# Graph layer with experts: one-bank products in four places, and a group's first one-hot row ahead of the wait for its sum

## The chip, the cores and the metric

The kernel runs on one core of a Trainium2 chip. The metric is the time of one execution on the device in microseconds (us), as a median of runs.

## The reference

A layer norm, two hypergraph convolutions over 12,500 nodes of 256 features and 200,000 weighted edges, and a dense mixture of eight experts. The edges are sorted by destination, and low nodes have far more of them than high ones. What matters here is the aggregation of each convolution:

```python
h = jax.nn.relu(x @ w1 + b1)
msg = ew[:, None] * h[src]
agg = jax.ops.segment_sum(msg, dst, num_segments=x.shape[0])
h = agg @ w2 + b2
...
src = jax.random.randint(key2, (200000,), 0, 12500)
dst = (12500 * jax.random.uniform(key3, (200000,)) ** 2.0).astype(jnp.int32)   # sorted afterwards
```

## The kernel before

Edges are handled in groups of four tiles of 128. For the later groups GpSimd gathers the source rows of each tile from HBM, and TensorE multiplies them by one-hots that VectorE makes (`onehots`); VectorE then adds a group's sum to `agg`. The low groups, whose destinations lie within 3 to 7 nodes, are not gathered: for each of their tiles a "hot" product of a one-hot of the source's lane (`LO`, by ScalarE) with one of its block and destination (`HW`, by VectorE in `hot_rows`, three buffers) adds up a small dense matrix (`hot_add`), which is stored in sheets (`front`), loaded again and multiplied with all of `h` in units spread behind the groups. The first aggregation makes the sheets with windows of 6 and 7 first, whose products take two PSUM banks, and then those with windows of 3 to 5, whose products take one (`hot_shape`); the second makes one sheet, with windows of 7. All this is interleaved: behind the products of gathered group q TensorE does the hot products of that group and some units, and VectorE the group's sum, then hot rows and hot additions, then additions of finished sheets (`seg_add`). `pX` is two pairs of banks of PSUM; a hot product takes pair t % 2, so it waits for the addition two tiles back.

Of the kernel before, what the change touches and what calls it, by code (L numbers as in the profile page):

```python
def build(nc, a, out):
# [8 lines left out]
    P = 128  # L10
# [5 lines left out]
    CH = TPC * P  # L16
# [22 lines left out]
    for i, (w, runs) in enumerate(SHEETS):  # L39
        count = sum(m for m, n, win in runs)  # L40
# [45 lines left out]
    def sem(name):  # L86
        return top.enter_context(nc.semaphore(name))
# [4 lines left out]
    def ps(ctx, name, shape):  # L92
        return ctx.enter_context(nc.psum_tensor(name, shape, fp32))
# [35 lines left out]
    with top:  # L129
# [581 lines left out]
        NHOT = [GT * len(gs) for gs in HOT_G]  # L711

        def hot(layer, t):

            f, j = HOT_G[layer][t // GT], t % GT
            n, w, win = SEGS[seg_of[f]]
            return f, j, SEG_SEQ[layer].index(seg_of[f]), w, win

        def hot_shape(win):

            count = 1 if NB * win <= CH else 2
            x = NB * win // count
            return count, x, x + x % 2
# [6 lines left out]
        def hot_behind(layer, q):  # L730
            return [t for t, at in enumerate(hot_q[layer]) if at == q]

        def seg_end(layer, n):

            return GT * sum(SEGS[k][0] for k in SEG_SEQ[layer][:n + 1])
# [58 lines left out]
        for layer in range(2):  # L794
            at = []
            for k in ADD_SEQ[layer]:
                i, j = SEG_AT[k]
# [4 lines left out]
        def adds_behind(layer, q):  # L802
            return [n for n, at in enumerate(seg_at[layer]) if at == q]
# [8 lines left out]
        for layer in range(2):  # L812
            n_q, gap = NQL[layer], CHUNK_GAP[layer]
            free = [max(ready[c] - FGL[layer], 0) if c >= FRONT_C[layer] else max(seg_at[layer]) + 2 for c in range(NCH)]
# [10 lines left out]
        hot_m, hot_p, hot_a = sem("hot_m"), sem("hot_p"), sem("hot_a")  # L825
# [17 lines left out]
        def chunks_behind(layer, q):  # L843

            return [n for n, at in enumerate(order_q[layer]) if at == q and q < NQL[layer] - 1]

        def aggregate(layer):
# [3 lines left out]
            with ExitStack() as s:  # L851
# [17 lines left out]
                LO = [AH[1], AL]  # L869
                HW = [AH[0][:, :, :].rearrange("p k n -> p (k n)")[:, 0:WIN_W]] + [  # L870
                    sb(s, f"hw{layer}_{i}", [P, WIN_W], f32r)[:, :] for i in range(2)]
                RH = len(HW)
# [13 lines left out]
                pX = [ps(s, f"px{layer}_{i}", [P, 2 * CH]) for i in range(2)]  # L886
# [2 lines left out]
                banks += [pX[1][:, i * CH:(i + 1) * CH] for i in range(2)]  # L889
                pS = [v[:, 0:KC * P].rearrange("p (k n) -> p k n", k=KC) for v in banks]  # L890
                bank_of = [q % 2 if q <= hot_q[layer][-1] else q % 4 for q in range(NQL[layer])]
                E0, S0, B0, C0 = layer * NQL[0], layer * len(ADD_SEQ[0]), layer * NFL[0], layer * NCH

                H0, HG0, M0 = layer * NHOT[0], layer * len(HOT_G[0]), layer * len(SEG_SEQ[0])
# [3 lines left out]
                t = f"x{layer}"  # L898
# [28 lines left out]
                with nc.Block() as block:  # L927
# [74 lines left out]
                    def _(g):  # L1002
                        def hot_products(t):

                            f, j, m, w, win = hot(layer, t)
                            n = t // GT
                            g.wait_ge(hot_m, H0 + t + 1)
                            if j == 0:
                                g.wait_ge(hot_l, HG0 + n + 1)
                            if t >= 2:  # L1010
                                g.wait_ge(hot_a, H0 + t - 1)
                            count, x, wide = hot_shape(win)
                            for h in range(2):
                                for i in range(count):
                                    ins = g.matmul(pX[t % 2][:, i * CH:i * CH + wide], LO[n % 2][:, h, j * P:(j + 1) * P],  # L1015
                                                   HW[t % RH][:, i * x:i * x + wide], start=h == 0, stop=h == 1)
                            ins.then_inc(hot_p, 1)

# [32 lines left out]
                        for q in range(NQ):  # L1051
# [5 lines left out]
                            for k in range(KC):  # L1057
                                for t in tiles_of[q]:
                                    if k == 0:
                                        g.wait_ge(ga[t % R], gathered_value(layer, t))  # L1060
                                    ins = g.matmul(pS[bank_of[q]][:, k, :], G[t % R][:, k * P:(k + 1) * P], OH[t % RO][:, :],  # L1061
                                                   start=t == tiles_of[q][0], stop=t == tiles_of[q][-1])
# [136 lines left out]
                    def _(g):  # L1199
# [10 lines left out]
                        def hot_rows(t):  # L1210
                            f, j, m, w, win = hot(layer, t)
                            if t >= RH:
                                g.wait_ge(hot_p, H0 + t - RH + 1)
                            c = j * FG + f
                            count, x, wide = hot_shape(win)
                            x = (count - 1) * x + wide
                            g.tensor_scalar(HW[t % RH][:, 0:x], steps[:, 0:x], key_col[:, c:c + 1], None,
                                            ALU.is_equal).then_inc(hot_m, 1)

                        def hot_add(t):  # L1220
                            f, j, m, w, win = hot(layer, t)
                            at, slot = hot_slot[layer][t]
                            if slot == 0:
                                n = sum(x == at for x, i in hot_slot[layer])
                                at -= GT * HOT_G[layer][0] if layer else 0
                                g.load(hot_regs[0:n], window_row[0:1, at:at + n])
                            at = g.snap(hot_regs[slot], min_val=0, max_val=w - win)
                            count, x, _ = hot_shape(win)
                            v = A[m % 2][:, 0:NB * w].rearrange("p (i h c) -> p i h c", i=count, c=w)[:, :, :, bass.ds(at, win)]
                            x = pX[t % 2][:, 0:count * CH].rearrange("p (i x) -> p i x", i=count)[:, :, 0:x]  # L1230
                            x = x.rearrange("p i (h c) -> p i h c", c=win)
                            if count == 1:
                                v, x = v[:, 0, :, :], x[:, 0, :, :]
                            if m == 0 and t == 0 or seg_end(layer, m - 1) == t:
                                g.wait_ge(hot_z, M0 + m + 1)
                            g.wait_ge(hot_p, H0 + t + 1)
                            if t >= 1:
                                g.wait_ge(hot_a, H0 + t)
                            g.tensor_tensor(v, v, x, ALU.add).then_inc(hot_a, 1)  # L1239
# [54 lines left out]
                        for q in range(NQ):  # L1294
                            if q + AG < NQ:
                                onehots(q + AG)
                            if q % BATCH == 0:
                                k = min(BATCH, NQ - q)
                                g.load(regs[0:k], base_row[0:1, FGL[layer] + q:FGL[layer] + q + k])
                            base = g.snap(regs[q % BATCH], min_val=0, max_val=N - 1)  # L1300
                            win = agg[:, :, bass.ds(base, P)]
                            g.wait_ge(g_mm, E0 + q + 1)
                            if q >= 1:
                                g.wait_ge(g_add, E0 + q)
                            if q >= 1 and (added := sum(len(adds_behind(layer, x)) for x in range(q))):
                                g.wait_ge(f_add, S0 + added)
                            if q == ZERO_Q[layer]:
                                g.wait_ge(agg_set, UPPER_SET[layer])
                            if q == 0:
                                g.wait_ge(window_in, 16 * (layer + 1))  # L1310
                                if layer == 0:
                                    g.wait_ge(agg_set, LOWER_SET)
                            g.tensor_tensor(win, win, pS[bank_of[q]][:, :, 0:P], ALU.add).then_inc(g_add, 1)  # L1313
                            for t in hot_behind(layer, q):
                                if t + RH - 1 < NHOT[layer]:
                                    hot_rows(t + RH - 1)
                                hot_add(t)
                            if adds_behind(layer, q):
                                g.wait_ge(g_add, E0 + q + 1)
                                for n in adds_behind(layer, q):  # L1320
                                    seg_add(n)
                            for n in chunks_behind(layer, q - 1):
                                halves_then_statistics(n)
# [779 lines left out]

        first_layer()
        aggregate(0)
        second_layer()
        aggregate(1)
        edges.close()

# [34 lines left out]
```

## Time and profile before

| | value |
|---|---|
| time, median of 3 runs | 4968.48 us (4968.08 to 4973.92) |
| profiled execution: its time, its span | 4970.73 us, 4968.9 us |
| mean granted TensorE clock of it | 0.958 |
| TensorE matmul busy | 4528.2 us (91%) |
| VectorE busy | 2745.7 us (55%) |
| GpSimd busy | 2251.9 us (45%) |

The stages of the span, from the view of busy time by windows (columns: window, its length, busy time and instructions of each engine, granted TensorE clock, DMA share, GB/s):

```profile
750.00:1000.00 250.00, 238.46 (x1405) 196.31 (x1405) 184.09 (x540) 172.05 (x451) 189.43 (x198) 0.99 0.76 247
1000.00:1250.00 250.00, 216.72 (x1228) 184.37 (x1227) 165.93 (x440) 137.39 (x311) 182.50 (x189) 0.92 0.81 259
1250.00:1500.00 250.00, 250.00 (x1230) 172.85 (x1228) 102.88 (x284) 28.62 (x29) 189.04 (x189) 1.00 0.63 216
```

The columns of engines are TensorE matmul, TensorE weight load, VectorE, ScalarE and GpSimd. The first aggregation runs from about 168 to 1610 us, the second from about 1700 to 3120 us, and the experts fill the rest. Gathers, from the page (line, engine, operation, out<-in, count | busy us, mean ns | idle before, releaser):

```profile
L977 POOL DMA_INDIRECT wst<-h,src_col x1104 | 1070.5, 970 | 343.9 <-issue 327.0
L977 POOL DMA_INDIRECT f_xr<-h,src_col x550 | 533.2, 970 | 172.4 <-issue 163.0
L977 POOL DMA_INDIRECT f_u<-h,src_col x544 | 527.3, 969 | 168.0 <-issue 161.2
L1239 DVE TENSOR_TENSOR agg<-agg,px 128x686 f32 (+4 forms) x480 | 325.8, 679 | 146.9 <-PE px L1015 74.5
```

### The profile page before, as it was taken

What the parts mean: (1) busy time and instruction counts of PE and PEld (TensorE: products, weight loads), DVE (VectorE), ACT (ScalarE), POOL (GpSimd) and SP (SyncE); (2) the same over time, 40 slices, a digit from 0 to 9 for tenths busy, and PEclk for the clock granted to TensorE, in tenths of its full rate; (3) what the DMA queues carried; (4) which work ended last, traced back from release to release, by engine and by line L of the source; (5) the groups of instructions that cost most, each with busy time, mean ns of one, the idle gap of its engine ahead of it and who ended that gap; (6) DMA issues with size and microseconds to landing.
All of it is one profiled execution on the core that took longest, in us unless ns stands there. A gap on an engine that the chain in (4) does not pass through costs nothing. (4 is left out here: it accounts for less than half of the span.)

```text
span 4968.9 us, 71651 instructions
## 1 busy us (share of the span) xinstructions
PE 4528.2 (91%) x25891; PEld 3793.1 (76%) x25891; DVE 2745.7 (55%) x6577; ACT 2327.8 (47%) x3935; POOL 2251.9 (45%) x2403
## 2 busy tenths in 40 slices
PE   7779999997999688998889988499999999999999
PEld 6678877786666677667766677388888888888888
DVE  7677777776344763333333333566656655665665
ACT  5755567664111740000000000577777777777776
POOL 1577777777777377777777777400000000000000
PEclk9889999998999899999999998799999999999999
DMA  5579987787664297666766675200000000000000
GB/s 162 172 212 323 318 283 242 251 290 228 214 213 158 95 282 256 218 222 226 241 226 214 219 240 188 94 22 26 26 18 22 26 26 15 26 26 18 22 21 11
DMA packets 538312, 757.01 MB, mean 152 GB/s; under 512 B 166119, under 2 KB 429010, under 8 KB 531557
## 3 DMA queue, kind: packets, MB, share of 16 engines
q1 hardware_dynamic: 223728, 361.62, 20.7%
q0 software_dynamic: 107056, 290.75, 18.5%
q10 hardware_dynamic: 207173, 100.03, 7.3%
q8 instruction: 209, 3.42, 0.3%
q14 instruction: 146, 1.20, 0.1%
HBM read 614.57 MB, written 137.63 MB: 151 GB/s over the span
## 5 line engine op out<-in xcount | busy, mean ns | idle before, releaser
L977 POOL DMA_INDIRECT wst<-h,src_col x1104 | 1070.5, 970 | 343.9 <-issue 327.0
L1029 PE MATMUL pf<-work 128*128 128x288 f32 (+3 forms) x3528 | 1166.8, 467 | 30.1 <-DMA work<-front 29.9
L1029 PEld LDWEIGHTS pf<-work 128*128 128x128 f32 x3528 | 639.3, 193 | 299.8 <-issue 204.5
L1947 DVE TENSOR_TENSOR f_hl<-f_hf,f_hh 128x1024 fp32r<-128x1024 f32 (+1 forms) x400 | 479.7, 1199 | 692.4 <-ACT f_hf L1822 691.7
L1815 ACT ACTIVATE f_hh<-f_p,f_sh,f_sc 128x512 fp32r<-128x512 f32 (+1 forms) x800 | 571.0, 767 | 423.1 <-PE f_p L2043 421.6
L1174 ACT ACTIVATE ah<-agg 128x1024 fp32r<-128x1024 f32 (+1 forms) x50 | 51.8, 1037 | 1519.4 <-DVE agg L1313 1518.7
L1061 PEld LDWEIGHTS ps<-oh,wst 128*128 128x128 f32 x4416 | 577.1, 203 | 198.1 <-DMA wst<-h,src_col 117.0
L1061 PE MATMUL ps<-oh,wst 128*128 128x128 f32 x4416 | 605.5, 290 | 128.2 <-DMA wst<-h,src_col 126.0
L1206 DVE TENSOR_SCALAR oh<-lane,rel_col,ew_col 128x128 f32<-128x128 f32 x2198 | 618.4, 362 | 0.0
L977 POOL DMA_INDIRECT f_xr<-h,src_col x550 | 533.2, 970 | 172.4 <-issue 163.0
L977 POOL DMA_INDIRECT f_u<-h,src_col x544 | 527.3, 969 | 168.0 <-issue 161.2
L1822 ACT ACTIVATE f_hf<-f_p,f_sh,f_sc 128x512 f32<-128x512 f32 (+1 forms) x800 | 571.9, 774 | 0.0
L1313 DVE TENSOR_TENSOR agg<-agg,ps 128x256 f32 x386 | 162.0, 420 | 683.0 <-PE ps L1061 658.8
L1239 DVE TENSOR_TENSOR agg<-agg,px 128x686 f32 (+4 forms) x480 | 325.8, 679 | 146.9 <-PE px L1015 74.5
L1313 DVE TENSOR_TENSOR agg<-agg,px 128x256 f32 x164 | 69.1, 421 | 525.6 <-PE px L1061 525.4
L1959 DVE SCALAR_TENSOR_TENSOR f_x<-f_p,f_gate,f_x 128x256 f32<-128x256 f32 x784 | 324.2, 475 | 3.3 <-PE f_p L2100 3.3
L2100 PE MATMUL f_p<-Wo_hi,f_hh 128*128 128x256 f32 (+1 forms) x1568 | 315.2, 283 | 1.9 <-DVE f_x L1959 1.9
L2100 PE MATMUL f_p<-Wo_lo,f_hh 128*128 128x256 f32 (+1 forms) x1568 | 314.8, 282 | 0.0
L2100 PE MATMUL f_p<-Wo_hi,f_hl 128*128 128x256 f32 (+1 forms) x1568 | 314.4, 282 | 0.0
L2100 PEld LDWEIGHTS f_p<-Wo_hi,f_hh 128*128 128x128 f32 (+1 forms) x1568 | 253.0, 189 | 20.6 <-issue 4.4
L2043 PE MATMUL f_p<-f_hh,W_hi 128*128 128x512 f32 (+1 forms) x800 | 255.3, 400 | 1.3 <-ACT f_hf L1822 1.3
L2043 PE MATMUL f_p<-f_yh,W_hi 128*128 128x512 f32 (+1 forms) x800 | 247.8, 391 | 3.9 <-DVE f_yl L1898 2.4
(275 smaller groups left out, 7413.6 us busy)
## 6 DMA issues: line engine op xcount, KB each, us to landing
work<-h SPq DMA_DIRECT2D x216, 512.0 KB
work<-front SPq DMA_DIRECT2D x100, 576.0 KB
work<-front SPq DMA_DIRECT2D x50, 1024.0 KB
front<-agg ACTq DMA_DIRECT2D x37, 1200.0 KB, 11.3
work<-front SPq DMA_DIRECT2D x50, 816.0 KB
front<-agg ACTq DMA_DIRECT2D x25, 1600.0 KB, 9.0
wst<-h,src_col POOLq DMA_INDIRECT x1104
a_x<-in_x SPq DMA_DIRECT2D x24, 512.0 KB, 4.7
```

The source lines that it names most:

```text
L977: g.indirect_dma_start(G[t % R], None, h_dram[layer], bass.IndirectOffsetOnAxis(ap=src_col[:, col:col + 1], axis=0)).then_inc(ga[t % R], 16)
L1029: ins = g.matmul(pF[:, k, 0:count * w].rearrange("p (s c) -> p s c", c=w), HB[a % 2][0:r, n, k * P:(k + 1) * P], x, start=b == 0, stop=b = ...
L1061: ins = g.matmul(pS[bank_of[q]][:, k, :], G[t % R][:, k * P:(k + 1) * P], OH[t % RO][:, :], start=t == tiles_of[q][0], stop=t == tiles_of[ ...
L1206: ins = g.tensor_scalar(OH[t % RO][:, :], lane[:, :], rel_col[:, col:col + 1], ew_col[:, col:col + 1], ALU.is_equal, ALU.mult)
L1239: g.tensor_tensor(v, v, x, ALU.add).then_inc(hot_a, 1)
L1313: g.tensor_tensor(win, win, pS[bank_of[q]][:, :, 0:P], ALU.add).then_inc(g_add, 1)
L1815: ins = g.activation(hhi[l][q % 2][:, m, 0:nn], p[:, m, 0:nn], ACT.Relu, bias=shift[l][:, col], scale=scale[l][:, col])
L1822: ins = g.activation(hf[l][:, m, 0:nn], p[:, m, 0:nn], ACT.Relu, bias=shift[l][:, col], scale=scale[l][:, col])
L1947: g.tensor_tensor(hlo[l][q % 2][:, :, 0:nn], hf[l][:, :, 0:nn], hhi[l][q % 2][:, :, 0:nn].bitcast(fp32), ALU.subtract).then_inc(f_lo[l], 1)
L1959: ins = g.scalar_tensor_tensor(X1[0:r, j, :], p3[0:r, j, :], gate[c % 2][0:r, j, e:e + 1], X1[0:r, j, :], ALU.mult, ALU.add)
L2043: ins = g.matmul(o[:, m, 0:nn], ww[:, k, m * P:(m + 1) * P], xx[:, k, 0:nn], start=i == 0 and k == 0, stop=i == 2 and k == KC - 1)
L2100: ins = g.matmul(p3[0:r, j, :], x[:, k, j * P:j * P + r], w[:, k, :], start=n == 0 and k == 0, stop=n == 2 and k == KC - 1)
```

## The change

A tile whose product needs one bank takes one of four places (four banks) instead of one of two pairs, so that its product waits for the addition four tiles back. At the change-over from two-bank to one-bank tiles the first ones wait for all that stand in their way. Besides, VectorE makes the first hot row that belongs behind a group's sum before it waits for that sum's products, and not after the sum; the others stay where they were. The count of hot row buffers (three) stays.

```diff
--- before.py
+++ after.py
@@ -889,6 +889,20 @@
                 banks += [pX[1][:, i * CH:(i + 1) * CH] for i in range(2)]
                 pS = [v[:, 0:KC * P].rearrange("p (k n) -> p k n", k=KC) for v in banks]
                 bank_of = [q % 2 if q <= hot_q[layer][-1] else q % 4 for q in range(NQL[layer])]
+
+                one_bank = [t for t in range(NHOT[layer]) if hot_shape(hot(layer, t)[4])[0] == 1]
+                hot_one = one_bank[0] if one_bank else NHOT[layer]
+                assert one_bank == list(range(hot_one, NHOT[layer]))
+
+                def hot_place(t):
+                    n = t - hot_one
+                    return pX[t % 2][:, :] if n < 0 else pX[n // 2 % 2][:, n % 2 * CH:(n % 2 + 1) * CH]
+
+                def hot_free(t):
+
+                    n = t - hot_one
+                    return max(t - 1, 0) if n < 0 else hot_one if n < 4 else t - 3
+
                 E0, S0, B0, C0 = layer * NQL[0], layer * len(ADD_SEQ[0]), layer * NFL[0], layer * NCH
 
                 H0, HG0, M0 = layer * NHOT[0], layer * len(HOT_G[0]), layer * len(SEG_SEQ[0])
@@ -1007,12 +1021,13 @@
                             g.wait_ge(hot_m, H0 + t + 1)
                             if j == 0:
                                 g.wait_ge(hot_l, HG0 + n + 1)
-                            if t >= 2:
-                                g.wait_ge(hot_a, H0 + t - 1)
+                            if (free := hot_free(t)):
+                                g.wait_ge(hot_a, H0 + free)
+                            place = hot_place(t)
                             count, x, wide = hot_shape(win)
                             for h in range(2):
                                 for i in range(count):
-                                    ins = g.matmul(pX[t % 2][:, i * CH:i * CH + wide], LO[n % 2][:, h, j * P:(j + 1) * P],
+                                    ins = g.matmul(place[:, i * CH:i * CH + wide], LO[n % 2][:, h, j * P:(j + 1) * P],
                                                    HW[t % RH][:, i * x:i * x + wide], start=h == 0, stop=h == 1)
                             ins.then_inc(hot_p, 1)
 
@@ -1227,7 +1242,7 @@
                             at = g.snap(hot_regs[slot], min_val=0, max_val=w - win)
                             count, x, _ = hot_shape(win)
                             v = A[m % 2][:, 0:NB * w].rearrange("p (i h c) -> p i h c", i=count, c=w)[:, :, :, bass.ds(at, win)]
-                            x = pX[t % 2][:, 0:count * CH].rearrange("p (i x) -> p i x", i=count)[:, :, 0:x]
+                            x = hot_place(t)[:, 0:count * CH].rearrange("p (i x) -> p i x", i=count)[:, :, 0:x]
                             x = x.rearrange("p i (h c) -> p i h c", c=win)
                             if count == 1:
                                 v, x = v[:, 0, :, :], x[:, 0, :, :]
@@ -1299,6 +1314,8 @@
                                 g.load(regs[0:k], base_row[0:1, FGL[layer] + q:FGL[layer] + q + k])
                             base = g.snap(regs[q % BATCH], min_val=0, max_val=N - 1)
                             win = agg[:, :, bass.ds(base, P)]
+                            if hot_behind(layer, q) and hot_behind(layer, q)[0] + RH - 1 < NHOT[layer]:
+                                hot_rows(hot_behind(layer, q)[0] + RH - 1)
                             g.wait_ge(g_mm, E0 + q + 1)
                             if q >= 1:
                                 g.wait_ge(g_add, E0 + q)
@@ -1312,7 +1329,7 @@
                                     g.wait_ge(agg_set, LOWER_SET)
                             g.tensor_tensor(win, win, pS[bank_of[q]][:, :, 0:P], ALU.add).then_inc(g_add, 1)
                             for t in hot_behind(layer, q):
-                                if t + RH - 1 < NHOT[layer]:
+                                if t > hot_behind(layer, q)[0] and t + RH - 1 < NHOT[layer]:
                                     hot_rows(t + RH - 1)
                                 hot_add(t)
                             if adds_behind(layer, q):
```

## Rows read from the trace of the kernel before

**Rows 1.** What ended GpSimd's idle time ahead of gathers, L977: us, times

```profile
  PE ps L1061: 23.8, 35
  PE px L1061: 9.3, 25
```

**Rows 2.** Waits of 700 to 1215 us: us in total, times, longest us

```profile
PE px L1015 <- DVE agg L1239: 19.1, 10, 6.7
PEld px L1015 <- DVE hw L1217: 18.1, 5, 7.0
...
POOL wst L977 <- PE ps L1061: 6.4, 7, 3.2
POOL f_xr L977 <- PE ps L1061: 4.3, 1, 4.3
```

**Rows 3.** Timeline, longest stall of 908 to 924 us: start, length [idle before]

```profile
919.89 0.42 DVE L1217 TENSOR_SCALAR hw<-agg,key_col 128x392 fp32r<-128x392 f32 x1
...
920.93 0.99 PE L1015 MATMUL px<-hw,ah 128*128 128x392 f32 x2 [6.72 <-DVE agg L1239]
```

## Prediction

> The change acts in the first aggregation, from about 700 us, about where the tiles with one-bank products begin, to 1215 us, when the last of them ends. What sets the pace there is GpSimd, which issues the 2198 gathers (944 to 946 ns each at the median, with a gap of 0.3 us that waits for nothing). Only a wait of that engine for TensorE can be won back: over both aggregations it waited 23.8 and 9.3 us for it [rows 1], and in the stretch that the change touches mainly 6.4 and 4.3 us [rows 2].
>
> The change takes a wait out of TensorE: a product of these tiles now needs the addition four tiles back instead of two. TensorE waited 19.1 us for such additions there [rows 2]. But the longest of those waits, 6.72 us, and the one for the one-hot row, 7.02 us, are the same moment: VectorE was late with additions of finished sheets and with the group's own one-hots, and made the hot row at 919.89, 0.42 us before the product could go [rows 3]. There are only three row buffers, so that row is still needed; it moves ahead of the sum (0.42 us), and the addition of 0.56 us behind it no longer counts. So such a stall loses about 1 us of 7. With some ten stalls in the stretch [rows 2], TensorE gains 5 to 10 us, and no engine's work changes. It has up to four groups of slack behind the gathers, so GpSimd feels about half: I expect 4 us, perhaps 1 of them in the stage after it, where TensorE is still full.
>
> Sum: 4968.5 - 4 = 4964.5 us. At best all of the waits for TensorE in the first aggregation go, some 20 us.
>
> The strongest way to the other side: the row ahead of the wait holds back the group's sum, by 0.42 us in each of about 100 groups where the sum was ready already, and a tenth of that reaches the gathers, 4 us, so 4972 us.
>
> I predict 4964.5 us, 8 times in 10 between 4955 and 4971. Faster by over 0.2%: 0.18; within 0.2%: 0.77; slower by over 0.2%: 0.05.

## The result

The change made the kernel slower: 4988.41 us (median of 9 runs, 4981.82 to 4994.16) against 4971.85 us for the kernel before beside it (9 runs, 4968.08 to 4974.11). The ratio is 1.0035, with a 95% interval of 1.0025 to 1.0045, so some 17 us. The profiled execution spans 4990.9 us against 4968.9.

The page after, busy time by engine and the groups that answer to those of the page before (line, engine, operation, out<-in, count | busy us, mean ns | idle before, releaser):

```profile
PE 4534.0 (91%) x25891; PEld 3794.0 (76%) x25891; DVE 2746.5 (55%) x6577; ACT 2329.6 (47%) x3935; POOL 2274.0 (46%) x2403
...
L991 POOL DMA_INDIRECT wst<-h,src_col x1104 | 1084.0, 982 | 342.4 <-issue 330.5
L991 POOL DMA_INDIRECT f_xr<-h,src_col x550 | 539.7, 981 | 172.6 <-issue 164.3
L991 POOL DMA_INDIRECT f_u<-h,src_col x544 | 529.5, 973 | 168.8 <-issue 161.0
L1254 DVE TENSOR_TENSOR agg<-agg,px 128x686 f32 (+4 forms) x480 | 326.9, 681 | 185.8 <-PE px L1030 120.6
```

VectorE is as busy as before (2746.5 against 2745.7 us), over as many instructions. But GpSimd is busy for 2274.0 us and not 2251.9, with the same 2198 gathers: 22 us more, the whole difference of the spans. Its idle time did not grow. What ended it ahead of gathers, us and times, where [rows 1] had 23.8 and 9.3:

```profile
  PE ps L1076: 21.2, 29
  PE px L1076: 6.8, 17
```

The waits of 700 to 1215 us that answer to [rows 2] (us, times, longest):

```profile
PEld px L1030 <- DVE hw L1232: 14.3, 7, 4.5
...
PE px L1030 <- DVE hw L1232: 11.5, 5, 4.3
...
POOL f_xr L991 <- PE ps L1076: 4.7, 2, 4.4
POOL wst L991 <- PE ps L1076: 3.7, 4, 1.3
```

The wait for an addition two tiles back (19.1 us) is gone, as the places meant, and TensorE waits 11.5 us for the row in its stead. Where the 22 us went is seen in the gathers' line by windows; before (L977) and then after (L991), stretch, its length, busy us and gathers, granted clock, DMA share, GB/s:

```profile
200.00:700.00 500.00, 380.23 (x394) 0.94 0.90 279
700.00:1200.00 500.00, 372.78 (x387) 0.98 0.78 252
```

```profile
200.00:700.00 500.00, 384.11 (x380) 0.95 0.88 273
700.00:1200.00 500.00, 373.67 (x386) 0.97 0.77 251
```

From 200 to 700 us, where nearly all tiles still have two-bank products and the four places do nothing, 380 gathers were issued and not 394. From 700 to 1200 us, where the places act, the pace is the same. One such gather on the timeline (start us, length us, engine, line):

```profile
328.27 0.95 POOL L991 DMA_INDIRECT f_xr<-h,src_col  x1 [0.31 <-issue]
328.44 1.10 DVE L1221 TENSOR_SCALAR oh<-lane,rel_col,ew_col 128x128 f32<-128x128 f32 x4
329.47 0.51 DVE L1232 TENSOR_SCALAR hw<-agg,key_col 128x588 fp32r<-128x588 f32 x1
329.52 1.27 POOL L991 DMA_INDIRECT f_xr<-h,src_col  x1 [0.30 <-issue]
329.90 0.40 DVE L1330 TENSOR_TENSOR agg<-agg,ps 128x256 f32 x1
```

The row that the change moved starts right behind the one-hots. The gather that starts 0.05 us after it takes 1.27 us and not 0.95: it ends 0.81 us after the row does (329.47 + 0.51 = 329.98; 329.52 + 1.27 = 330.79). Over both traces this comes out the same. An undisturbed gather takes 946 ns, the median before. If a hot row is running 124 ns after the gather's start, has run for 210 ns or more and has more than 14 ns left, the gather is longer by what is left of the row, within 14 ns: 84 of 85 such cases before, 88 of 90 after. There is a second such point 831 ns after the start, but for a row behind a sum or a hot addition it took a longer run: in the first 808 gathers before, rows that had run 200 to 350 ns there held 0 of 42, and those of 350 ns or more 27 of 30 (gathers that were longer for another reason left out, here and in later counts at this point).

With that rule each longer gather can be put down to the instruction that held it. Worked out so from the trace of every kernel of this study, for the first 808 gathers (those of the hot products in the first aggregation; us lost, and number of gathers, by what held them), with the time from the first of them to the 809th and GpSimd's waits for TensorE in it:

```
                                    first row   other rows  one-hots   longer, all  waits  808 gathers
before                               6.4 (50)    6.0 (44)   3.5 (59)      17.9      13.4     1038.1
the change                          16.3 (78)   11.2 (70)   4.1 (43)      35.7      12.6     1055.2
row ahead alone                     16.5 (84)    9.9 (66)   4.8 (49)      33.2      18.7     1058.6
four places alone                    6.7 (49)    5.8 (46)   4.0 (57)      18.1      14.4     1039.3
change, row by tensor_tensor        29.5 (98)   13.0 (100)  3.7 (57)      53.5       3.8     1064.1
change, tensor_tensor ahead of row   9.8 (52)   12.1 (87)   1.4 (28)      35.0       7.1     1048.8
change, row with a sum               0.0 (0)     7.2 (51)   3.5 (55)      12.4      15.5     1034.7
change, tensor_reduce ahead of row   8.1 (50)   13.7 (92)   3.2 (50)      26.4       9.1     1042.3
```

"First row" is the one that the change moves. The last column follows from the two before it, within 0.2 us: 17.8 us more of longer gathers less 0.8 us of waits is the 17.1 us of the change. The rest of its 22.0 us in the profiled executions: 1.9 us less before the first gather, 2.5 us more up to the second aggregation and 4.3 us more in it. The three parts do not add up to "longer, all": some 2 us are left in most kernels, 4.1 in the change, and 7.3 and 8.5 in the two with a tensor_tensor. In these two most of the rest is gathers that were held by one instruction right behind another, three of them for 1130 ns in the kernel with the tensor_tensor row; in the change five gathers fit no such chain.

Of the 17.8 us, 16.4 fell on the first 400 gathers, where the moved rows are longest (588 or 687 elements).

### The profile page after: what moved, and what is told of

It reads as the page before. It is cut to its first block and busy times, and to the rows that moved or that the text cites. A ratio compares the mean times of both kernels' runs of the same rounds, so it can differ in the third digit from the quotient of the medians.

```text
span 4990.9 us, 71651 instructions
## 1 busy us (share of the span) xinstructions
PE 4534.0 (91%) x25891; PEld 3794.0 (76%) x25891; DVE 2746.5 (55%) x6577; ACT 2329.6 (47%) x3935; POOL 2274.0 (46%) x2403
## 5 line engine op out<-in xcount | busy, mean ns | idle before, releaser
L991 POOL DMA_INDIRECT wst<-h,src_col x1104 | 1084.0, 982 | 342.4 <-issue 330.5
L991 POOL DMA_INDIRECT f_xr<-h,src_col x550 | 539.7, 981 | 172.6 <-issue 164.3
L991 POOL DMA_INDIRECT f_u<-h,src_col x544 | 529.5, 973 | 168.8 <-issue 161.0
```

Source lines behind the costliest of these rows:

```text
L991: g.indirect_dma_start(G[t % R], None, h_dram[layer], bass.IndirectOffsetOnAxis(ap=src_col[:, col:col + 1], axis=0)).then_inc(ga[t % R], 16)
```

## The experiments

The theory: the hot row holds GpSimd up in the middle of a gather, and does so more where it stands now. Rival 1: the four places cause the loss. Rival 2: the row ahead of the wait holds back the group's sum, and all that waits for it comes later.

### The hot row ahead of the wait, alone

```diff
+                            if hot_behind(layer, q) and hot_behind(layer, q)[0] + RH - 1 < NHOT[layer]:
+                                hot_rows(hot_behind(layer, q)[0] + RH - 1)
                             g.wait_ge(g_mm, E0 + q + 1)
...
-                                if t + RH - 1 < NHOT[layer]:
+                                if t > hot_behind(layer, q)[0] and t + RH - 1 < NHOT[layer]:
```

> The kernel before with the hot row ahead of the wait alone; the places of the products stay two pairs. Theory (the row, now right behind the one-hots, holds up GpSimd in the middle of gathers): slower than before by 14 to 20 us, gathers in all over 2270 us busy against 2251.9 before, the loss in the first 400 gathers of each aggregation. Rival 1 (the four places cause it): within 4 us of before. Rival 2 (the row holds back the group's sum and with it TensorE): slower as well, but with more of GpSimd's idle time ended by TensorE than the 33 us of before, and gathers of unchanged length.

Measured: 4994.79 us against 4974.05, ratio 1.0043 (1.0026 to 1.0060), some 21 us slower. Its gathers, from the page:

```profile
L977 POOL DMA_INDIRECT wst<-h,src_col x1104 | 1080.9, 979 | 344.6 <-issue 328.6
L977 POOL DMA_INDIRECT f_xr<-h,src_col x550 | 538.0, 978 | 174.2 <-issue 162.4
L977 POOL DMA_INDIRECT f_u<-h,src_col x544 | 528.7, 972 | 170.6 <-issue 158.8
```

This half of the change has the whole loss, and the gathers are longer nearly as in the change (2268.3 us busy on GpSimd in all, just under the 2270 expected; the loss of 21 us is just over the 14 to 20). The gathers' time over 946 ns grew by 15 us in the first 400 of the first aggregation and by 1 us in the first 400 of the second, so that part of the expectation held for the first alone. The waits for TensorE also rose, from 33 to 40 us over the span, which the table has as 5.3 us in the first 808 gathers; one profile doesn't tell whether that part is rival 2's.

### The four places, alone

```diff
-                            if hot_behind(layer, q) and hot_behind(layer, q)[0] + RH - 1 < NHOT[layer]:
-                                hot_rows(hot_behind(layer, q)[0] + RH - 1)
                             g.wait_ge(g_mm, E0 + q + 1)
...
-                                if t > hot_behind(layer, q)[0] and t + RH - 1 < NHOT[layer]:
+                                if t + RH - 1 < NHOT[layer]:
```

The lines are against the change, the ones of the run before it against the kernel before.

> The four places alone; every hot row stays behind the sum. Theory: within 4 us of before, rather 0 to 3 us faster, with GpSimd's gathers at about 2252 us busy. Rival 1 (the places cause the loss): slower by 14 to 20 us. Rival 2: like the theory.

Measured: 4972.06 us against 4974.05, ratio 1.0002 (0.9993 to 1.0012): no difference. Its gathers are as long as before:

```profile
L991 POOL DMA_INDIRECT wst<-h,src_col x1104 | 1068.5, 968 | 345.9 <-issue 329.8
```

Rival 1 falls. The places also bring nothing that can be measured.

### The moved row by tensor_tensor

```diff
+                            if ahead:
+                                g.tensor_tensor(HW[t % RH][:, 0:x], steps[:, 0:x], key_col[:, c:c + 1].broadcast_to([P, x]),
+                                                ALU.is_equal).then_inc(hot_m, 1)
+                            else:
...
-                                hot_rows(hot_behind(layer, q)[0] + RH - 1)
+                                hot_rows(hot_behind(layer, q)[0] + RH - 1, ahead=True)
```

This and all that follow are against the change; the other rows keep their tensor_scalar.

> The whole change, but the row that is made ahead is made by tensor_tensor (with the key broadcast) and not by tensor_scalar: the same values, at the same place in VectorE's order, by an operation that is no shorter (estimated 0.7 us for 687 elements from the additions of 686, against 0.57). Theory (it is the form of tensor_scalar that holds GpSimd up): the gathers lose no time to these rows any more, their excess over 946 ns falls from 74 us to 40 to 55, and the kernel is within 5 us of before. Rival 2 (place in the order, sum held back): as slow as the change or slower by another 2 to 10 us, since the row is longer. Rival 1: as slow as the change.

Measured: 5002.00 us against 4974.05, ratio 1.0059 (1.0042 to 1.0076), 28 us slower. The expectation of the theory fell (the gathers' time over 946 ns rose to 89 us and did not fall to 40 to 55): by the time alone this is rival 2's result. The trace shows why it is not. VectorE's rows by form, 160 to 720 us, and then the gathers:

```profile
L1233 DVE TENSOR_TENSOR hw<-agg,key_col 128x687 fp32r<-128x687 f32 x46 | 40.0, 870 | 2.4 <-issue 2.4
L1236 DVE TENSOR_SCALAR hw<-agg,key_col 128x687 fp32r<-128x687 f32 x32 | 18.7, 583 | 0.0
```

```profile
L991 POOL DMA_INDIRECT wst<-h,src_col x1104 | 1087.1, 985 | 338.8 <-issue 331.0
```

The loss is again in the gathers' length (53.5 us over in the first 808, and 3.8 us of waits for TensorE, which is 10 less than before). A tensor_tensor with both inputs in SBUF holds gathers too, and longer, being 870 ns long. It does so at the first point alone: 98 gathers were held by it at 124 ns and none at 831 ns. So the theory was too narrow, it isn't the form of tensor_scalar; and this run could not tell it from rival 2 by time.

### A short tensor_tensor between the one-hots and the row

```diff
+                            g.tensor_tensor(pause[:, :], lane[:, 0:64], lane[:, 64:P], ALU.add).then_inc(spacer_s, 1)
...
                             if hot_behind(layer, q) and hot_behind(layer, q)[0] + RH - 1 < NHOT[layer]:
+                                spacer()
                                 hot_rows(hot_behind(layer, q)[0] + RH - 1)
```

> The whole change, with a short tensor_tensor of 64 elements, which computes nothing that is used, between the one-hots and the row ahead of the wait. Theory in its narrow form (a tensor_scalar that starts right behind another leaves GpSimd no way in between, one that starts behind a tensor_tensor mostly does): half or more of the loss goes, 4 to 10 us slower than before. Wide form (every long tensor_scalar at that place costs as much, whatever stands ahead of it): 15 to 22 us slower than before. Rival 2: slower than the change by 1 to 5 us, as VectorE has more to do.

Measured: 4979.87 us against 4974.05, ratio 1.0010 (1.0000 to 1.0020), some 5 us slower. By time that is the narrow form. But the gathers are as much longer as in the change (35.0 us); in the first 808 the time came back as fewer waits for TensorE. The pause has two inputs in SBUF, like the row of the last run, and held 25 gathers itself, for 3.2 us; ten more were held by one-hots and then by the pause, and four by one-hots, the pause and the row, one behind the other. It was the wrong instruction for the question.

### The moved row with a sum beside it

```diff
+                            if ahead is not None:
+                                g.tensor_scalar(HW[t % RH][:, 0:x], steps[:, 0:x], key_col[:, c:c + 1], None, ALU.is_equal,
+                                                ALU.add, accum_out=counts[:, ahead:ahead + 1]).then_inc(hot_m, 1)
+                            else:
...
-                                hot_rows(hot_behind(layer, q)[0] + RH - 1)
+                                hot_rows(hot_behind(layer, q)[0] + RH - 1, ahead=q)
```

> The whole change, but the row ahead of the wait is made by tensor_scalar with a sum of its elements beside it (which nothing uses). [...] Rival 2 (place in the order and length: the group's sum and all behind it come later): as slow as with the tensor_tensor, 20 to 30 us slower than before.

The question is whether the loss goes with the row's place and length (rival 2) or with the instruction that makes it. That a row made this way would hold no gather, and so win the loss back, was an estimate of the author, which no earlier run had shown.

Measured: 4964.12 us against 4968.75, ratio 0.9990 (0.9980 to 0.9999). The loss is gone, though VectorE works longer. Two lines of its page, VectorE's rows of 160 to 720 us by form, and a gather on the timeline:

```profile
PE 4517.5 (91%) x25891; PEld 3781.5 (76%) x25891; DVE 2797.9 (56%) x6797; ACT 2329.3 (47%) x3935; POOL 2248.0 (45%) x2403
...
L992 POOL DMA_INDIRECT wst<-h,src_col x1104 | 1067.3, 967 | 345.7 <-issue 327.0
```

```profile
L1234 DVE TENSOR_SCALAR_CACHE_REDUCE hw<-agg,key_col 128x687 fp32r<-128x687 f32 x46 | 42.4, 922 | 3.2 <-issue 3.2
```

```profile
366.40 1.11 DVE L1222 TENSOR_SCALAR oh<-lane,rel_col,ew_col 128x128 f32<-128x128 f32 x4
367.42 0.92 DVE L1234 TENSOR_SCALAR_CACHE_REDUCE hw<-agg,key_col 128x687 fp32r<-128x687 f32 x1
367.50 0.95 POOL L992 DMA_INDIRECT f_u<-h,src_col  x1 [0.30 <-issue]
```

The row is at the same place, right behind the one-hots, and takes 922 ns, longer than the 870 of the tensor_tensor, so it has at least the length that rival 2's forecast supposes; a second instruction of 81 ns reads out the sum behind it. The gather that runs under all of it takes its 0.95 us. Not one gather of the first aggregation was held by such a row, though such a row had run for 300 ns or more at the first point of 67 gathers and at the second of 75. All gathers were 48 us over 946 ns each, against 89 with the tensor_tensor row and 51.7 before. Against the tensor_tensor row, each by its ratio to the kernel before, that is 34 us (0.9990 against 1.0059). Rival 2 falls as the cause of the loss: the row's place and length cost little or nothing. That it is nothing at all isn't shown, as this kernel is also spared the 6.4 us that first rows cost before, and GpSimd waited 15.5 us for TensorE in the first 808 gathers and not 13.4.

### A tensor_reduce between the one-hots and the row

```diff
+                            g.tensor_reduce(pause[:, 0:1], lane[:, 0:64], AX.X, ALU.max).then_inc(spacer_s, 1)
...
                             if hot_behind(layer, q) and hot_behind(layer, q)[0] + RH - 1 < NHOT[layer]:
+                                spacer()
                                 hot_rows(hot_behind(layer, q)[0] + RH - 1)
```

> The whole change, with a tensor_reduce of 64 elements, which computes nothing that is used, between the one-hots and the row ahead of the wait; the earlier pause was a tensor_tensor of two tensors in SBUF and held up 25 gathers of the first aggregation itself. Narrow form of the theory (it matters that the row starts right behind one-hots): what its holds cost the first aggregation falls from 16 us to 8 to 10, the excess over 946 ns in all from 74 us to 62 to 67, and the kernel is 5 to 12 us slower than before. Wide form (only the place counts): excess 71 to 77 us, 13 to 20 us slower than before.

Measured: 4971.29 us against 4968.75, ratio 1.0008 (0.9999 to 1.0018).

```profile
L994 POOL DMA_INDIRECT wst<-h,src_col x1104 | 1074.8, 974 | 340.6 <-issue 331.0
```

The moved rows cost the first 808 gathers 8.1 us and not 16.3, and all gathers are 59.9 us over 946 ns each, against 73.8 in the change and 51.7 before. With 212 ns of another instruction ahead of it the row costs about what it did behind the sum. By the costs the narrow form holds (8 to 10 us expected for the moved rows), and the time came out a little better than it said (some 3 us slower, with an interval that takes in no difference, and not 5 to 12).

The reduce also starts the row 0.2 us later. In the first 808 gathers both can be looked at. At the second point the instruction ahead matters: rows that had run 200 to 300 ns there held 13 of 21 gathers right behind the one-hots and 0 of 16 behind the reduce. At the first point, rows that had run 100 to 200 ns held 6 of 10 behind the reduce and 9 of 13 behind the one-hots, so that what was saved there (6.1 us and not 10.7) isn't shown to come from the instruction ahead; the shift of the row against the gathers is as good a reason.

## Why the prediction was wrong

**The main cause.** The kernel is slower because the moved hot rows (the one-hots that VectorE makes for the tiles that are not gathered) hold GpSimd up in the middle of gathers, which set the pace of the aggregations. In the profiled executions GpSimd was busy 2274.0 us after and 2251.9 us before with the same 2198 gathers, and the span grew by 22.0 us. With the row ahead of the wait alone the kernel took 4994.79 us against 4974.05 (ratio 1.0043), with the four places alone 4972.06 (1.0002). With the whole change, but the moved row made by a tensor_scalar that also sums its elements, which takes 922 ns for 687 elements and not 570 (the median of such rows in the change) and held no gather of the first aggregation, it took 4964.12 us against 4968.75 (0.9990).

**GpSimd sets the pace: right.** The first 808 gathers, those up to the end of the hot products of the first aggregation, took 17.1 us longer in the profiles, and the kernel 17 us. That is also why a few hundred ns on some gathers could count at all.

**"Only a wait of that engine for TensorE can be won back": the step that failed.** It treated a gather's length as fixed, at the median of 944 to 946 ns. The page before gave a mean of 970 ns beside it. The difference was 51.7 us over all gathers (each against 946 ns), more than the 33 us of waits in which the prediction looked for its gain. It was mainly the cost of VectorE's instructions on GpSimd, 15.9 us of it by hot rows and one-hots in the first 808 gathers and 26.8 us by the splitting of `agg`, and it changes when such instructions are moved. With the change the moved rows' part rose from 6.4 to 16.3 us and the other rows' part from 6.0 to 11.2 us.

**"No engine's work changes": right for VectorE, wrong for GpSimd.** VectorE was busy 2746.5 us and 2745.7 us before.

**TensorE gains 5 to 10 us, and GpSimd feels half, 4 us: of the right order, and not felt.** In the stretch of 700 to 1215 us TensorE had waited 19.1 us for additions two tiles back. That wait is gone and 11.5 us for the row came in its place, so 8 us of these waits were won, as the prediction argued from the three row buffers. But GpSimd's waits for TensorE in the first 808 gathers went only from 13.4 to 12.6 us. The four places alone left the time where it was (4972.06 us against 4974.05).

**The way to the other side: held-back sums, 4 us.** It had the right instruction and the wrong path. The prediction feared that the row delays the group's sum, and put a chance of 0.05 on a kernel slower by over 0.2%. A row of 922 ns at that place delays the sum by more than the change's row does, and that kernel was no slower than the one before. What delayed was the row's hold on GpSimd. A small part by the feared path stays possible: with the row ahead of the wait alone, GpSimd also waited 18.7 us for TensorE in the first 808 gathers and not 13.4.

**Why the place matters.** A gather can be held at two points, 124 and 831 ns after its start. At the first, a row behind a group's sum or a hot addition (tensor_tensors with one input in PSUM) that had run for 100 to 200 ns held it in 4 of 37 cases before the change. Right behind the one-hots it did in 11 of 15, and in 40 of 40 from 210 ns on (both aggregations). At the second the difference is larger: of rows that had run 200 to 350 ns, those behind the sum held 0 of 28, and those behind the one-hots 23 of 31. Estimated from these counts, each moved row holds gathers over some 100 ns more of its length. In the first 808 gathers the first point went from 39 held gathers and 4.9 us to 50 and 10.7 us, and the second from 12 and 1.6 us to 37 and 6.6 us. With a tensor_reduce of 212 ns between the one-hots and the row, the row cost 8.1 us and not 16.3, and the kernel was at 1.0008 of before; how much of that is the instruction ahead and how much the row's later start, that kernel doesn't separate. What also stays open is why the rows that were not moved also hold more gathers (70 against 44). They stand behind the same instructions as before. Their phase against the gathers may have shifted, but no run isolates it.

## What to carry to other kernels

Where one engine's stream of like instructions sets the pace, compare their mean with their median first: here a mean of 970 over a median of 946 ns was mainly contention with another engine (42.7 of 51.7 us before), and moving another engine's work can change it either way without any wait in the profile. On VectorE, judge an instruction beside GpSimd's gathers by its form and its inputs and not by its length alone: here a row of 922 ns that held nothing beat one of 570 ns that held gathers. Where such an instruction can't be avoided, try it elsewhere than straight behind others like it; here that place cost the most.

## What the runs showed of the hardware

- A gather is held at two points, 124 and 831 ns after its start, until the VectorE instruction that holds it ends, and then takes its remaining time (822 and 115 ns). Before the change 84 of 85 gathers whose first point fell into a tensor_scalar hot row that had run 210 ns or more and had over 14 ns left were longer by what was left of it, within 14 ns; of 43 with a row that had run less than 100 ns, none was. At the second point before the change, rows that had run 200 to 350 ns held 0 of 42 in the first 808 gathers.
- Kinds of instruction differ. tensor_scalar from SBUF to SBUF (687 elements in 570 ns at the median) holds at both points: in the first 808 gathers of the change, moved rows held 50 at the first and 37 at the second. tensor_tensor with both inputs in SBUF (870 ns) holds at the first alone: 98 gathers there, none at the second. tensor_tensor with one input in PSUM (group sums and hot additions) held none of the 463 gathers before the change whose first point fell into one with over 14 ns left. tensor_scalar with a sum (922 ns) holds at neither: where it had run 300 ns or more, 0 of 67 gathers at the first point and 0 of 75 at the second. A tensor_tensor row held an indirect gather by up to 0.86 us. Why gathers are held, and by some forms and not by others, no run shows.
- Before the change the largest such loss was another, which all these kernels have and the change leaves nearly as it is: the subtraction that splits `agg` for the next product, a tensor_tensor of 128x1024 with both inputs in SBUF (L1264 before, mean 1218 ns), held 22 gathers of the first aggregation for 14.3 us and 22 of the second for 12.5 us.
